# Decoder layer, 16 sequences of 256 x 256: cross attention scores taken from the context itself, with Wq Wk^T multiplied once, and the first loads joined and reordered

**Trace summary.** How to read it: one execution, slowest core, us unless ns; L and a number is a source line. 1 busy time by engine, 2 the same in 40 slices (tenths; PEclk the granted TensorE clock), 3 DMA queues, 4 the chain that set the end, 5 groups by cost and what they waited for, 6 DMA issues and landing times.

```text
span 1179.3 us, 28939 instructions
## 1 busy us (share of the span) xinstructions
PE 1129.1 (96%) x9152; PEld 935.2 (79%) x9152; DVE 887.0 (75%) x2842; ACT 673.9 (57%) x2066; POOL 587.8 (50%) x921
## 2 busy tenths in 40 slices
PE   3899999999999999999999999999999999999964
PEld 3788888888888888888888888888888888887642
DVE  5545677678778787877778777787877778787875
ACT  3556546666565665646566565555656556566433
POOL 4544737455554644546364454635545464554130
PEclk9899999999999999999999999999999999999988
DMA  8321232313223231322332132232223223221220
GB/s 279 89 55 46 54 90 64 87 44 77 58 56 85 78 79 38 93 57 64 86 78 69 42 89 63 66 86 78 56 55 85 61 73 77 59 67 53 55 64 28
DMA packets 81303, 85.04 MB, mean 72 GB/s; under 512 B 12802, under 2 KB 68226, under 8 KB 81154
## 3 DMA queue, kind: packets, MB, share of 16 engines
q1 hardware_dynamic: 81156, 83.20, 27.6%
HBM read 19.96 MB, written 4.19 MB: 20 GB/s over the span
## 4 chain that ended last, share of the span: by engine, by line
PE 92%; SPq 3%; DVE 2%; issue 1%; POOL 1%; DMA 1%; ACT 1%; POOLq 0%; DVEq 0%; ACTq 0%
PE bank L589 15%; PE y_bank L645 9%; PE bank L599 8%; PE bank L620 7%; PE bank L631 6%; PE bank L741 5%; PE bank L610 5%; PE bank L571 5%; PE bank L552 4%; PE bank L608 4%; PE bank L729 3%; PE bank L712 3%; PE bank L535 3%; PE bank L759 2%; PE bank L633 2%; PE bank L685 2%
## 5 line engine op out<-in xcount | busy, mean ns | idle before, releaser
L505 POOL TENSOR_SCALAR probs<-probs,row_inv 128x128 f32<-128x128 f32 (+1 forms) x512 | 211.5, 434 | 197.3 <-DVE row_inv L999 196.6
L498 POOL TENSOR_TENSOR qk_rot<-qk_rot,rope_sin 128x512 f32<-128x512 f32 x128 | 175.3, 1370 | 233.5 <-DVE rope_sin L980 233.4
L804 ACT ACTIVATE probs<-scores,neg_max 128x128 f32<-128x128 f32 (+1 forms) x512 | 226.1, 447 | 39.3 <-DVE neg_max L991 37.2
L1007 DVE TENSOR_REDUCE m_max<-bank 128x2 f32<-128x512 f32 x256 | 162.2, 680 | 50.8 <-PE bank L712 50.8
L991 DVE CUSTOM_DVE_ANT_0 scores<-bank,mask_s 128x128 f32<-128x128 f32 (+1 forms) x512 | 151.0, 349 | 38.6 <-PE bank L610 38.3
L860 ACT ACTIVATE m_probs<-bank 128x512 f32<-128x512 f32 x256 | 136.6, 595 | 55.0 <-PE bank L729 51.1
L521 POOL TENSOR_TENSOR q_inv<-q_ss,power 128x4 f32<-128x4 f32 x128 | 128.4, 1020 | 57.3 <-DVE q_ss L1099 57.3
L815 ACT ACTIVATE probs_t<-bank 128x384 f32<-128x384 f32 x256 | 110.8, 487 | 63.9 <-PE bank L620 63.9
L979 DVE TENSOR_TENSOR qk_rot<-bank,rope_s 128x512 f32<-128x512 f32 x128 | 87.6, 684 | 56.9 <-PE bank L589 56.6
L589 PE MATMUL bank<-x_t_high,wqkv_high 128*128 128x256 f32 x512 | 113.9, 304 | 13.2 <-DVE x_t_low L930 13.2
L645 PE MATMUL y_bank<-wout_s,o_t 128*128 128x256 f32 x512 | 126.4, 379 | 0.0
(11 more groups left out here) (177 smaller groups left out, 2405.8 us busy)
## 6 DMA issues: line engine op xcount, KB each, us to landing
qk_t<-qk_rot SPq DMA_DIRECT2D x256, 128.0 KB, 2.5
fk_parts<-fk_high SPq DMA_DIRECT2D x128, 64.0 KB, 2.1
fq_parts<-fq_high SPq DMA_DIRECT2D x128, 64.0 KB, 2.1
x_in<-in_x_cols SPq DMA_DIRECT2D x16, 256.0 KB, 3.1
c_t<-in_ctx_cols SPq DMA_DIRECT2D x16, 256.0 KB, 3.3
z<-in_x SPq DMA_DIRECT2D x16, 256.0 KB, 2.8
fk_parts<-fk_low SPq DMA_DIRECT2D x64, 64.0 KB, 2.1
fq_parts<-fq_low SPq DMA_DIRECT2D x64, 64.0 KB, 2.1
```

The lines of the kernel that those rows point to most:

```text
L498: nc.gpsimd.tensor_tensor(tile, tile, rope_sin[n % 2][:, :], ALU.add).then_inc(rot_done, 1)
L505: ins = nc.gpsimd.tensor_scalar(tile, tile, row_inv[:, n % STAT_SLOTS, t:t + 1], 1.0, ALU.mult, ALU.mult)
L804: ins = nc.scalar.activation(probs[:, n % P_SLOTS, lo:hi], scores[:, n % S_SLOTS, lo:hi], ACT.Exp, bias=neg_max[:, at, t:t + 1], scale=-1. ...
L1007: nc.vector.tensor_reduce(m_max[:, quad % 2, at:at + 2], both(ring.bank("m_scores", b, m)), AX.X, ALU.max, negate=True).then_inc(m_max_don ...
```

**Old kernel.**

- median of 3 runs: 1178.89 us (1178.69 to 1178.94)
- profiled execution, its own time: 1181.08 us
- its span: 1179.3 us
- PE (TensorE matmul) busy: 1129.1 us, 96%
- PEld (weight load, beside PE) busy: 935.2 us, 79%
- DVE (VectorE) busy: 887.0 us, 75%
- ACT (ScalarE) busy: 673.9 us, 57%
- POOL (GpSimd) busy: 587.8 us, 50%
- mean granted TensorE clock: 0.988

**Task.**

```python
x = _layernorm(x + attn_ref(x, W_qkv, W_out))
x = _layernorm(x + xattn_ref(x, ctx, ctx, Wq, bq, Wk, bk, Wv, bv))
x = _layernorm(x + ffn_ref(x, ...))          # 16-head attention with routed gates

def xattn_ref(query, key, value, Wq, bq, Wk, bk, Wv, bv):
    q = query @ Wq + bq
    k = key @ Wk + bk
    v = value @ Wv + bv
    probs = softmax(q @ k.T / sqrt(256), axis=-1)
    return probs @ v
```

**Modification.**

- `xk` is gone. The scores (x1 Wq + bq)(c Wk + bk)^T become (x1 M + Wk bq) c^T plus a number for each row, x1 (Wq bk) + bq bk, with M = Wq Wk^T. A new step `mix`, for the first sequence alone, makes M (i = 0: 4 matmuls of 256 columns, copied out by ScalarE) and the three bias vectors (i = 1). In TensorE's order `mix` i = 0 is at -36.35, ahead of the first `unit` at -32.81, and waits for the cross weights; `mix` i = 1 is at -0.81, just ahead of `scores`. Seven `unit` steps stand ahead of the first `scores`, where six did.
- The new step `own` makes the number of each row on VectorE: a product of 128x512, a sum over it, and an addition. `cross_scores` on VectorE has two small operations more, which subtract and add it to the negated row maximum.
- Weights and vectors come in joined arrays: 9 small vectors and columns in 2 loads, the three cross weights in one, the three of the third block in one, Wp with the gate in one. Their order is now vectors, columns, Wout, cross weights, context, x, the third block's weights, Wp; all still stand ahead of the first packing in SyncE's order. `y`, `xv`, `xq` and `ffn` wait only for what they read.
- The context tile is read by `cross_scores` too, so that the next context is loaded after it.
- The places of all steps are other ones.

```diff
-ONCE = ("split", "soft")
+ONCE = ("split", "soft", "load", "mix")
...
 PLACES
-    "unit": (-30.25, -28.25, -17.92, -10.83, -7.05, -5.45, 3.74, 4.84, 24.38, 26.74, 30.1, 33.76),
-    "pack": (-19.59, 17.84, 28.43, 36.64),
-    "scores": (0, 16.73, 29.42, 40.45, 40.94, 55.47, 60.29, 79.07),
+    "load": (-324.34, -289.12, -281.69, -277.92, -259.34),
+    "pack": (-48.88, -22.1, -6.65, 4.41),
+    "mix": (-35.77, -0.23),
+    "unit": (-32.8, -32, -19.11, -12.99, -11.36, -9.24, -3.67, 7.75, 19.76, 30.24, 33.08, 36.03),
+    "scores": (0, 12.34, 24.79, 43.18, 43.28, 52.63, 59.38, 70.83),
...
 LATER["tensor"]:  + "mix": -0.58, "unit": -0.01, "scores": -0.72, "xq": 11.24
 LATER["sync"]:    + "load": -0.72, "pack": 16.31
...
@@ block.sync
-                for i, w in zip(range(len(chunks), N_CHUNKS), (fwq, fwk, fwv)):
-                    sp.dma_start(parts(i)[0], w.rearrange("(k p) n -> p k n", p=P)).then_inc(chunk_loaded[i], 16)
-                sp.dma_start(wout_s[:, :, :], w_out.rearrange("(k p) n -> p k n", p=P)).then_inc(w_loaded, 16)
-                sp.dma_start(temp_s[:, :], temperature.partition_broadcast(P)).then_inc(temp_loaded, 16)
-                sp.dma_start(c_t[:, :, :], columns(ctx_cols, 0)).then_inc(c_loaded, 16)
-                sp.dma_start(x1, rows(x, 0)).then_inc(x_again_loaded, 16)
-                for tile, w in zip(square.values(), (xwq, xwk, xwv)):
-                    sp.dma_start(tile[:, :, :], w.rearrange("(k p) n -> p k n", p=P)).then_inc(w_loaded, 16)
...
+                    if name == "load" and i == 0:
+                        sp.dma_start(vectors_s[:, :], vectors.partition_broadcast(P)).then_inc(vectors_loaded, 16)
+                        sp.dma_start(columns_s[:, :, :], bias_columns).then_inc(columns_loaded, 16)
+                    elif name == "load" and i == 1:
+                        sp.dma_start(wout_s[:, :, :], w_out.rearrange("(k p) n -> p k n", p=P)).then_inc(wout_loaded, 16)
+                    elif name == "load" and i == 2:
+                        sp.dma_start(cross_ws[:, :, :, :], cross_w.rearrange("s (k p) n -> p s k n", p=P))\
+                            .then_inc(cross_w_loaded, 16)
+                        sp.dma_start(c_t[:, :, :], columns(ctx_cols, 0)).then_inc(c_loaded, 16)
+                    elif name == "load" and i == 3:
+                        sp.dma_start(x1, rows(x, 0)).then_inc(x_again_loaded, 16)
+                        sp.dma_start(x2_kept[:, :, :, :], routed_w.rearrange("s (k p) n -> p s k n", p=P))\
+                            .then_inc(chunk_loaded[len(chunks)], 16)
...
                     elif name == "cT" and b + 1 < B:
                         sp.wait_ge(*ring.is_ready("xv", b, 0))
+                        sp.wait_ge(*ring.is_ready("cross_scores", b, 0))
@@ block.tensor
-                    elif name == "xk":
-                        ...
-                        by_column(step, c_t, square["xwk"])
+                    elif name == "mix":
+                        wq, wk = square["xwq"], square["xwk"]
+                        if i == 0:
+                            pe.wait_ge(cross_w_loaded, 16)
+                            by_column(step, wk, wq)
+                            continue
+                        pe.wait_ge(bk_wide_done, 1)
+                        bank = ring.take(pe, *step)
+                        bk = h_t[:, :, 0:P]
+                        for k in range(KC):
+                            nc.tensor.matmul(bank[:, 0:C], bk[:, k, :], wq[:, k, :], start=(k == 0), stop=(k == KC - 1))
...
-                        by_column(step, x1_t, square["xwq"])
+                        if b == 0:
+                            pe.wait_ge(mix_done, 2)
+                        by_column(step, x1_t, mix)
...
                                 ins = nc.tensor.matmul(bank[:, t * N:(t + 1) * N], xq_t[:, k, t * P:(t + 1) * P],
-                                                       xk_t[:, k, :], start=(k == 0), stop=(k == KC - 1))
+                                                       c_t[:, k, :], start=(k == 0), stop=(k == KC - 1))
@@ block.scalar
-                        biased(xk_t, step, column["xbk"], xk_done)
+                    elif name == "mix" and i == 0:
+                        copy(flat(mix), step, mix_done)
@@ block.vector
+                    elif name == "own":
+
+                        dve.wait_ge(layer_done[0], b + 1)
+                        mark(nc.vector.tensor_tensor(z[:, 1, :, :], x1, rows_of(mix_row[:, :]), ALU.mult))
+                        settled()
+                        mark(nc.vector.tensor_reduce(own[:, :], z[:, 1, :, :], AX.X, ALU.add))
+                        settled()
+                        mark(nc.vector.tensor_scalar(own[:, :], own[:, :], mix_sum[:, 0:1], None, ALU.add))
...
-                        nc.vector.tensor_reduce(cross_stat[:, 0, :], both(ring.bank(*step)), AX.X, ALU.max, negate=True)\
+                        mark(nc.vector.tensor_reduce(cross_stat[:, 3, :], both(ring.bank(*step)), AX.X, ALU.max, negate=True))
+                        settled()
+                        mark(nc.vector.tensor_tensor(cross_stat[:, 3, :], cross_stat[:, 3, :], own[:, :], ALU.subtract))
+                        settled()
+                        nc.vector.tensor_tensor(cross_stat[:, 0, :], cross_stat[:, 3, :], own[:, :], ALU.add)\
                             .then_inc(cross_max_done, 1)
```

More of the change, by code:

```diff
@@ L72 @@
[L72 to L110, removed]
@@ new lines @@
+    "mask": (2.23, 23, 27.43, 46.26, 49.17, 55.92, 58.41, 73.54),
+    "exp": (8.87, 18.73, 33.23, 42.37, 50.31, 59.07, 70.46, 76.31),
+    "norm": (14.53, 24.87, 35.87, 46.31, 49.3, 61.77, 76.54, 78.65),
+    "turn": (32.86, 37.54, 47.84, 51.82, 62.92, 69.03, 87.6, 88.49),
+    "values": (44.82, 45.66, 57.1, 58.25, 77.83, 78.39, 89.68, 90.28),
+    "y": (54.13, 56.11, 66.07, 73.97, 88.52, 93.48, 99, 101.17),
+    "norm1": (78.88,),
+    "soft": (84.14, 106.34, 133.44),
+    "xq": (106.12,),
+    "x1T": (112.02,),
@@ new lines @@
+    "own": (123.77,),
+    "cross_scores": (126.22,),
+    "stack_k": (126.48, 127.18, 148.33, 166.32),
+    "cross_values": (126.9,),
+    "cross_norm": (129.34,),
+    "xv": (130.21,),
+    "cross_turn": (142.01,),
+    "squares": (142.06,),
+    "norm2": (148.76,),
+    "z1": (152.43,),
+    "x2T": (156.68,),
+    "power": (161.17, 162.43, 162.77, 163.01, 171.58, 176.8, 176.96, 178.7),
+    "fq": (162.56,),
+    "z2": (169.05,),
+    "fqT": (174.24,),
+    "fk": (177.21,),
+    "stack_q": (178.39, 188.45, 199.26, 225.1),
@@ new lines @@
+    "scaled": (195.21,),
+    "cT": (207.05,),
+    "m_max": (210.99, 215.07, 219.44, 220.11, 236.33, 239.06, 249.18, 254.53),
+    "m_scores": (217.21, 220.13, 223.02, 227.07, 237.9, 241.08, 250.29, 253.59),
+    "m_turn": (228.06, 243.76, 245.46, 270.28),
+    "m_again": (240.73, 251.05, 264.34, 267.61, 291.63, 298.65, 305.59, 309.62),
+    "fv": (242.89,),
+    "m_exp": (244.04, 251.69, 266.91, 267.48, 295.27, 301.76, 306.73, 312.39),
+    "m_values": (261.71, 283.7, 306.33, 317.17),
+    "m_back": (270.26, 301.79, 304.68, 319.54),
@@ L114 @@
+    "v_copy": (305.35,),
+    "hT": (340.26,),
+    "ffn": (350.74, 352.36),
+    "factor": (356.8,),
+    "gate": (366.76,),
+    "sum3": (375,),
+    "norm3": (424.06,),
+    "gate_exp": (497.5,),
 }
 LATER = {
[L116 to L147, removed]
+    "tensor": {"cT": 28.66, "cross_turn": 0.34, "cross_values": 21.58, "exp": -7.48, "fk": -0.46, "fq": -0.83,
+               "fqT": 26.71, "fv": -10.35, "gate": -5.71, "gate_exp": -2.01, "hT": -4.5, "load": -33.65,
+               "m_again": 0.46, "m_back": 8.84, "m_exp": -77.31, "m_max": 2.59, "m_scores": -0.38, "m_turn": 1.42,
+               "m_values": 0.58, "mask": -20.92, "mix": -0.58, "norm": 0.65, "norm2": -0.18, "norm3": -0.02,
+               "own": -18.95, "pack": 54.28, "power": 11.87, "scaled": -42.63, "scores": -0.72, "soft": 27.39,
+               "split": 3.1, "stack_k": -2.89, "sum3": -19.12, "turn": -0.48, "unit": -0.01, "v_copy": -11.12,
+               "values": 0.34, "x1T": 1.78, "xT": 59.75, "xq": 11.24, "y": -5.24, "z1": 22.39},
@@ new lines @@
+    "vector": {"cross_norm": 0.05, "cross_turn": -4.47, "cross_values": -25.49, "exp": 70.22, "factor": 11.08,
+               "ffn": 13.8, "fk": 5.48, "fqT": 25.27, "fv": -11.45, "gate": -13.77, "gate_exp": 31.46, "hT": -4.46,
+               "load": -0.62, "m_again": 1.88, "m_back": 8.76, "m_exp": -20.38, "m_max": 1.88, "m_turn": 0.12,
+               "m_values": 19.23, "mask": -3.26, "mix": -0.1, "norm": -0.28, "norm1": 28.02, "norm2": 1.67,
+               "norm3": -9.32, "scaled": -0.38, "soft": 0.32, "split": -14.7, "squares": 22.19, "stack_q": 25.11,
+               "sum3": 8.29, "v_copy": 0.2, "values": -11.05, "x2T": -0.13, "xT": 23.62, "xq": 12.3, "y": -10.22,
+               "z1": -50.46, "z2": -21.71},
@@ new lines @@
+    "scalar": {"cT": -0.13, "cross_scores": 5.29, "cross_values": 23.94, "exp": -1.68, "factor": 7.88, "fq": 22.75,
```

(93 more changed lines are left out.)

66 lines of the change are left out of this document (20 added, 46 removed).

**Outcome.** The edit saved 1.7% of the run time.

| | before | after |
|---|---|---|
| median | 1178.91 us (1178.69 to 1180.91, 4 runs) | 1162.55 us (1159.82 to 1163.21, 4 runs) |
| span of the profiled execution | 1179.3 us | 1160.2 us |
| ratio | | 0.9834, 95% interval 0.9816 to 0.9852 |

The kernel is 1.7% faster, by 16.4 us in the medians. The two profiled executions lie 19.1 us apart; that of before took 2.2 us more than its median, that of after 0.6 us less. What follows about the parts of the time is read from the two traces, and so adds up to 19.1.

A forecast was written before the change was run, and what follows sets the result against it. TensorE was taken to bound the steady part, busy 200.00 of 200 us. The sum was 1178.9 - 27.7 + 2.5 (start) + 1 (end) = 1154.7 us, stated as 1154, range 1147 to 1163.

The forecast's parts named there:

- The removed 27.7 us: Steady part: one `xk` costs TensorE 1.73 us, sixteen are 27.7 us, all counted as gain because TensorE bounds that part.
- the new places of the steps: Whole kernel: moving the other steps to other places was put at plus or minus 3 us.
- The start, 2 to 3 us lost: Start: TensorE waits for cross weights until some 23 us, first scores near 39 us; net loss 2 to 3 us.
- No charge for VectorE in the steady part: Steady part: `own` and two small operations add about 6 us in 200 to VectorE's 157, still below TensorE; cost nothing.
- The strongest way to a slower kernel: VectorE, waiting in `own` and `cross_scores`, holds TensorE over 2 us a sequence; with later start about 1190 us; slower 0.04.
- The end, 1 us lost: Last 79 us: VectorE is busier than TensorE, so one `own` may cost 1 to 2 us; 1 in the sum.

**Why the prediction was right, and where its terms were not.**

The kernel was forecast at 1154 us (1147 to 1163) and took 1162.55 us: faster, as forecast, just inside the range, with 16.4 us of gain where 24.9 were forecast.

**The main cause of the measured gain.** Sixteen times four float32 matmuls, the key projection of the cross attention, are gone from a TensorE that was busy for 200.00 of 200 us in the steady part, and a new order of the steps lets TensorE close up over the hole. From the first to the last cross attention the span is 25.4 us shorter, 15 times 1.69 us, against 15 times 1.73 us of removed matmuls. The removal does not do it without the order. With the projection left out in the old order the kernel took 1173.9 us (ratio 0.9930), and the interval from one sequence's cross scores to the next one's fell by 0.54 us. With all the new arithmetic in the old order it took 1187.4 us, slower than before (ratio 1.0056). The new order with the projection still in was not tried; since the interval fell by 1.88 us (69.51 to 67.63) and the projection takes 1.73, there is little left for it to gain by itself, but that is argued and not measured.

**The removed 27.7 us, all put down as gain.** The size came out, the reason given was too short. The prediction read "PE busy 200 of 200 us" as "what is taken from PE is gained", and treated the new places of the steps as plus or minus 3 us. The runs put them at about 25 us: 1187.4 us in the old order against 1162.6 us in the new. That the sum still came near is in part luck: it rests on an order whose worth was not worked out.

Why the old order didn't close up is seen in two places. TensorE goes strictly in order, and the removed step stood between the transpose of x1 and the projection xq, which reads ScalarE's copy of it. Without it TensorE stood idle for 0.85 us a sequence there. The Trainium skill, in "TensorE: Matmul & The Clock Gate", Part 2, step by step, says that matmuls stay in program order and only weight loads are pulled ahead; the trace agrees, TensorE stood idle 0.69 us for the copy, 15 times, though the next step of its list could have run: moved ahead of xq, it started 0.43 us behind the transpose.

The stand at the copy is the one that catches the eye, but VectorE is what bound this stretch. It reads xq out of its PSUM bank as the last of a row of operations without a pause, 5.37 us behind the start of the transpose, with the projection in and with it left out. The third block's scores, which take that bank next, started 0.50 us behind the end of the read before, and 0.10 us behind it without the projection. So only 0.4 us could be gained up to there. With xq moved into cover on TensorE and behind the next mask on VectorE, the stand at the copy was gone, yet the interval went only from 68.97 to 68.68 us: TensorE then stood for a row maximum of VectorE, 11 times.

The new order moved both: xq stands behind a unit and a turn, where the copy is covered, and its bank is next taken 1.18 us behind the end of VectorE's read (551.00 against 549.82 us in the trace), where the old order without the projection had 0.10. With this one step put directly behind the transpose again on TensorE alone, the kernel took 1192.4 us, with 0.93 us more behind the transpose and 1.0 us of idle time at a PSUM bank that VectorE read too late. Which further waits the new order removes one by one was not tried.

**The start, 2 to 3 us lost.** Right, and for the reasons given: TensorE started at 22.77 us instead of 13.2 (about 23 forecast), the first scores came at 39.2 us (near 39 forecast). With the first removed projection taken out of the 1.6 us that the start is longer, the cost of the start is 1.6 + 1.73 = 3.3 us.

**No charge for VectorE in the steady part.** Right: without the new `own` and its two small operations the interval was 67.62 us, with them 67.63. The strongest way to a slower kernel, TensorE held by the in-order VectorE for over 2 us a sequence, did not come about in the new order. In the old one it did in small: the new arithmetic in the old order had an interval 0.57 us longer than that order with the projection alone left out, with 2.8 us of waits for VectorE's `fv` and `xv` in the whole steady part that the other did not have.

**The end, 1 us lost.** This is the term that was mis-sized: from the last xq to the end it takes 87.6 us instead of 82.9, 4.7 us more. `own` is at most a small part, since without it the kernel took 1160.8 us, 1.7 less, with overlapping intervals. The new order is not shown to be the whole of it either: the new arithmetic in the old order had 87.7 us there. All 4.7 us arise ahead of the last transposes of the heads, which start 69.0 us behind the last xq before and 73.8 after; the piece behind them takes 13.8 us in both. A part of it is the granted clock. Stretches of the kernel before in its end (the granted clock is third from the right):

```profile
1131.20:1134.40 3.20, 2.91 (x15) 2.39 (x13) 2.99 (x11) 1.05 (x3) 0.00 (x0) 0.50 0.20 53
...
1141.40:1148.10 6.70, 5.34 (x37) 3.17 (x37) 3.69 (x10) 2.08 (x6) 0.61 (x1) 0.50 0.30 75
```

and of the kernel after:

```profile
1092.60:1095.90 3.30, 3.30 (x25) 2.29 (x18) 3.04 (x5) 1.47 (x3) 0.61 (x1) 0.53 0.06 18
1109.70:1126.50 16.80, 13.04 (x87) 8.68 (x87) 10.94 (x34) 5.60 (x11) 0.95 (x2) 0.50 0.24 61
```

Before, TensorE worked 2.91 + 5.34 = 8.3 us at the low level there, after 3.30 + 13.04 = 16.3 us. The same sixteen matmuls of the third block's values take 1.93 us at the low level (at 1119.16 us in the kernel after) and 1.07 us at the high one (at 1126.99). Taken as twice the time, the low level costs an estimated 4.1 us before and 8.2 us after, 4 us more. That would fit the 4.7 us, but two other kernels say that the estimate is too high. With one projection of the last sequence moved ahead (1162.2 us in all), TensorE did 8.1 us at the low level ahead of the last transposes, as little as before, and they still came 71.3 us behind the last xq, 2.3 us later than before. And in the old order with the projection left out, TensorE did 17.2 us at the low level, yet the end was 84.9 us, only 2.0 longer than before, all of it in the last piece. So the clock accounts for at most some 2.5 us of the 4.7, and for less if the moved projection gained anything. The rest came with the new order or the new arithmetic, and which of the two costs it stays open. The Trainium skill says on the same page, Part 1, that the number of slow matmuls at a kernel's start differs from run to run of the same kernel. It speaks of the start and not of the end; the records agree as far as they go, since the four runs of after spread over 3.4 us and their mean granted clocks over 0.981 to 0.989.

**What is left.** Of the 8.6 us between forecast and result, the end is 3.7 (4.7 for 1), the start and the steady part 1.4 (3.3 for 2.5, and 25.4 for 26.0), 2.7 the difference between the profiled executions (19.1 apart) and the medians (16.4), and 0.7 the rounding of the sum down to 1154.

**What to carry to other kernels.**

Work that is taken from an engine that is busy all the time is gained only if the steps around it close up. So look at what stood before and behind it, and at two things. If the step behind reads another engine's copy of the step before, the removed work was the cover of that copy, and something else has to be put there, here a unit and a turn of another part of the pipeline. And if a later step takes a PSUM bank that an in-order engine reads out at a fixed place of its own list, that place is the limit, however short TensorE's list becomes; here it left 0.4 us of 1.73. A wait that a view names is not yet the one that binds: ask what comes next, and by how much it would have had to wait anyway. When a step moves on one engine, move its reader too. And judge such a change together with its order: the same arithmetic measured 0.6% slower in the old order and 1.7% faster in the new one.

**What the runs showed of the hardware that was not expected.**

- In the end of the kernel, where TensorE waits for chains of small steps, the granted clock falls to 0.5 at a place that differs from kernel to kernel: from 1109.7 us for 17 us in the kernel after, and from 1143.6 us on when one projection had been moved. The last piece of the kernel took 13.8 us where it fell behind TensorE's last work, 16.1 to 16.2 us in the five kernels where it fell ahead of the final projection and stayed low, and 15.4 us where only 3.5 us of the piece were low.
- A single load of 768 KB, issued at 10.55 us directly behind 1.7 MB of vectors and weights, landed after 12.18 us. SyncE took 3.4 us to issue it and 3.1 us for the one behind it, where a load usually took 0.4 to 0.8 us. The size of the load is not the reason: in the kernel before, the load directly behind the same 1 MB of Wout has 8 KB, and took 3.37 us to issue. Both timelines of SyncE (start, length), before and after:

```profile
11.10 0.92 SPq L403 DMA_DIRECT2D wout_s<-in_w_out  x1
12.07 3.37 SPq L404 DMA_DIRECT2D temp_s<-in_temperature  x1
```

```profile
10.07 0.44 SPq L420 DMA_DIRECT2D wout_s<-in_w_out  x1
10.55 3.41 SPq L422 DMA_DIRECT2D cross_ws<-in_cross_w  x1
14.01 3.07 SPq L424 DMA_DIRECT2D c_t<-in_ctx_cols  x1
```

So joining loads freed SyncE less than their number suggests: the last load was issued at 20.6 us, before at 24.9 us.
